# Three DMA queues in the opening, and the third chunk's additions all on GpSimd

**Trace summary.** One profiled execution on the slowest core, in us unless ns is written; L12 is line 12 of the kernel. 1 busy time (PEld: TensorE's weight loads), 2 busy tenths in 40 slices (PEclk: granted clock), 3 DMA queues, 4 the chain that ended last, 5 costly groups with the idle time before them and its releaser, 6 DMA issues.

```text
span 206.3 us, 3610 instructions; the slowest of 8 cores (201.8 to 206.3 us)
## 1 busy us (share of the span) xinstructions
PE 195.2 (95%) x1331; PEld 137.4 (67%) x1331; DVE 162.7 (79%) x271; ACT 107.8 (52%) x207; POOL 122.1 (59%) x78
## 2 busy tenths in 40 slices
PE   8859998898999999999999999999999989999993
PEld 8758457584846447864386666456555669999993
DVE  1243479899999999897995589579985798999963
ACT  2042422765448217791488488387830446695430
POOL 8620190198999983999699997724000004878540
PEclk9966999999999999999999999999999999999999
DMA  5880177387240004100000000000000000001012
GB/s 131 197 236 7 45 170 205 78 179 203 68 105 22 2 19 106 37 3 3 0 0 6 0 3 0 1 2 3 0 3 0 0 0 3 0 0 52 4 67 85
DMA packets 8449, 10.56 MB, mean 51 GB/s; under 512 B 2864, under 2 KB 5168, under 8 KB 8432
## 3 DMA queue, kind: packets, MB, share of 16 engines
q1 hardware_dynamic: 6784, 7.38, 13.5%
q0 software_dynamic: 1072, 2.89, 5.9%
q10 hardware_dynamic: 576, 0.07, 0.2%
HBM read 2.92 MB, written 1.05 MB: 19 GB/s over the span
## 4 chain that ended last, share of the span: by engine, by line
PE 70%; DVE 18%; DMA 6%; ACT 2%; issue 2%; ACTq 1%; SPq 0%; DVEq 0%
DVE mpart L909 14%; PE psum L544 12%; PE psum L594 11%; PE psum L556 10%; PE psum L631 9%; PE psum L708 5%; DMA qkvb<-in_qkv_b 5%; PE psum L571 4%; PE psum L665 3%; PE psum L522 2%; PE psum L534 2%; PE psum L644 2%; PE psum L671 2%; PE psum L717 2%; PE psum L678 2%
## 5 line engine op out<-in xcount | busy, mean ns | idle before, releaser
L756 ACT ACTIVATE probs<-psum 128x512 f32<-128x512 f32 x144 | 76.0, 624 | 38.9 <-PE psum L544 30.6
L909 DVE TENSOR_REDUCE mpart<-psum 128x1 f32<-128x512 f32 x128 | 78.1, 679 | 5.8 <-PE psum L631 5.6
L860 POOL TENSOR_TENSOR acc<-acc,probs 128x1024 f32<-128x1024 f32 x26 | 62.3, 2413 | 5.5 <-DVE acc L1060 4.1
L544 PE MATMUL psum<-qs,ks 98*128 98x512 f32 x128 | 44.8, 420 | 0.9 <-ACT probs L756 0.7
L631 PE MATMUL psum<-ks,qs 96*128 96x512 f32 x128 | 43.9, 414 | 0.3 <-DVE part_lo L955 0.3
L544 PEld LDWEIGHTS psum<-qs,ks 98*128 98x128 f32 x128 | 23.8, 189 | 12.9 <-ACT probs L756 5.0
L631 PEld LDWEIGHTS psum<-ks,qs 96*128 96x128 f32 x128 | 23.5, 189 | 11.1 <-issue 2.8
L881 POOL TENSOR_TENSOR acc<-probs 128x1024 f32<-128x1024 f32 x4 | 9.8, 2455 | 34.5 <-ACT ks L758 34.5
L556 PE MATMUL psum<-probs,vt 128*32 128x512 f32 x256 | 29.9, 596 | 0.0
L860 POOL TENSOR_TENSOR acc<-probs 128x1024 f32<-128x1024 f32 x8 | 19.0, 2379 | 10.1 <-ACT probs L756 10.1
L1060 DVE TENSOR_TENSOR acc<-acc,probs 128x1024 f32<-128x1024 f32 x14 | 19.1, 1375 | 3.6 <-POOL acc L860 2.9
(11 more groups left out here) (100 smaller groups left out, 236.8 us busy)
## 6 DMA issues: line engine op xcount, KB each, us to landing
y<-in_x SPq DMA_DIRECT2D x4, 256.0 KB, 5.3
qs<-part_hi SPq DMA_DIRECT2D x16, 64.0 KB, 2.0
qs<-part_lo SPq DMA_DIRECT2D x16, 64.0 KB, 2.0
qs<-attn SPq DMA_DIRECT2D x16, 64.0 KB, 2.0
ks<-attn POOLq DMA_DIRECT2D x8, 128.0 KB, 4.1
ks<-part_lo POOLq DMA_DIRECT2D x7, 128.0 KB, 4.3
ks<-part_hi POOLq DMA_DIRECT2D x6, 128.0 KB, 4.4
out<-attn SPq DMA_DIRECT2D x3, 256.0 KB, 2.2
```

Source lines behind the costliest of these rows:

```text
L544: mm(dst, ks[g][0:ROWS, j, blk * P:(blk + 1) * P], qs[g][0:ROWS, c, j, :], start=True, stop=True).then_inc(s_st, 1)
L756: last = nc.scalar.activation(probs[:, n % PRING, part], src, ACT.Exp)
L860: pool.tensor_tensor(a, first, probs[:, n % PRING, :], ALU.add).then_inc(s_addp, 1)
L909: last = dve.reduce_max(mpart[:, TB * j + tb, half:half + 1], filled_bank, AX.X)
```

**Old kernel.**

| | before |
|---|---|
| median of 3 runs | 209.43 us (208.21 to 224.94) |
| the profiled execution's own time | 208.34 us |
| its span, slowest core (core 7) | 206.3 us; the cores span 201.8 to 206.3 |
| TensorE busy | 195.2 us, 95% of the span |
| VectorE busy | 162.7 us, 79% |
| ScalarE busy | 107.8 us, 52% |
| GpSimd busy | 122.1 us, 59% |
| chain that ended last | TensorE 70%, VectorE 18%, DMA 6%, ScalarE 2% |
| additions of two 128x1024 tiles | GpSimd x26, mean 2413 ns; VectorE x14, mean 1375 ns, median 1225 ns |
| TensorE waiting after 20 us | 3.7 us, the longest 1.1 us, for the column maxima |
| granted clock of the cores | 0.983 (core 7) to 1.000 |

**Computes.**

```python
# layer 0: group norm of 32 groups, 8 heads of 32 channels, projection, residual
h = (g - mu) * rsqrt(var + 1e-5) * gn_w + gn_b
q, k, v = split(qkv_w @ h + qkv_b)
w = softmax((q * ch**-0.25).T @ (k * ch**-0.25), axis=-1)
y = x + proj_w @ (w @ v) + proj_b
# layer 1: one head of 32 query channels, 256 value channels
attn = softmax((Wq @ y).T @ (Wk @ y), axis=-1)
out = gamma * ((Wv @ y) @ attn.T) + y
```

**Change tried.**

- SyncE's queue loads the first half of the channels of x and then the query and key weights; ScalarE's queue loads the second half of the channels and then the value weights; GpSimd's queue loads `gavg` and the three small tensors that ScalarE's queue loaded. Only `gavg` is waited for ahead of G1. The statistics go by halves of the positions.
- A square root of one column of ones stands at the head of ScalarE's work. `affine` computes the same Newton step in another order. The projections wait for the halves of h one by one. `AWAKE` goes from 17, 10, 3, 10 to 10, 9, 2, 10.
- In the third chunk of layer 0, block 5 of both pairs of heads is added by GpSimd and no longer by VectorE.
- The last addition of y for chunks 0 to 2 of layer 1 goes from VectorE to GpSimd.
- The orders of all engines and the PSUM banks are new.

```diff
-NEWTON = 1
...
-ADDER = ("-PPPPPPT","-PPPPVPT","-PPPPVPT","-PVVVVVT")
+ADDER = ("-PPPPPPT","-PPPPVPT","-PPPPPPT","-PVVVVVT")
 PIECES = 4
 PIECE = HALF // PIECES
 CONSTS = 9
-AWAKE = (17, 10, 3, 10)
+AWAKE = (10, 9, 2, 10)
...
-    "tensor": ("F7 M4 F M4 X M6 X M S M S M S5 M5 X M3 S M2 S2 M2 S2 M S M3 S M S F S M5 X M4 S2 M S2 M2 S M2 S "
...
+    "tensor": ("F7 M4 X M4 F M6 X M S M S2 M S4 M6 X M3 S M S2 M S4 M5 S M F S M5 X M5 S2 M S2 M3 V2 S M2 S M4 "
...
-    "sync": ("Q5 T Q2 T Q3 T Q4 T Q4 T3 O5 "),
-    "gpsimd": ("K9 A46 "),
...
+    "sync": ("Q6 T2 Q3 T Q5 T Q4 T3 O5 "),
+    "gpsimd": ("K9 A48 Y3 "),
...
+    "Y": [("Y", c) for c in range(LAST)],
...
+        def load_x(eng, k, n):
+
+            cols = slice(n * HALF, (n + 1) * HALF)
+            eng.dma_start(y[:, k, cols], x_v[:, k, cols]).then_inc(s_x[k][n], 16)
+
...
         def _(sp):
-            for k in range(KT):
-                for n in range(2):
-                    sp.dma_start(y[:, k, n * HALF:(n + 1) * HALF], x_v[:, k, n * HALF:(n + 1) * HALF]).then_inc(s_x[k][n], 16)
+            for n in range(2):
+                load_x(sp, 0, n)
             w_v = qkv_wT.rearrange("(k p) o -> p k o", p=P)
             sp.dma_start(wqkv[:, :, 0:2 * C], w_v[:, :, 0:2 * C]).then_inc(s_wqk, 16)
...
-                    sp.wait_ge(s_done, c + ms.stop if c == LAST else c + 1)
+                    if c == LAST:
+                        sp.wait_ge(s_done, ms.stop)
+                    else:
+                        sp.wait_ge(s_with_y, c + 1)
...
-                    for k in range(KT):
-                        pe.wait_ge(s_x[k][1], 16)
-                        keep_awake(AWAKE[1 + k])
-                    pe.wait_ge(s_norm_const, 16 * 4)
+                    for n in range(2):
+                        pe.wait_ge(s_x[0][n], 16)
+                        keep_awake(AWAKE[1 + n])
+                    pe.wait_ge(s_gavg, 16)
                     pe.wait_ge(s_stats, 1)
                     last = mm(dst[:, 0:KT], gavg[:, :], mv[:, :, 0], start=True, stop=True)
...
-                    if splits.index(e) in (0, 2):
-                        pe.wait_ge(s_h[n], KT)
                     col = t * C + g * P
                     for k in range(KT):
+                        if splits.index(e) in (0, 2):
+                            pe.wait_ge(s_h[k][n], 1)
                         last = mm(dst, wqkv[:, k, col:col + P], h[:, k, n * HALF:(n + 1) * HALF],
                                   start=(k == 0), stop=(k == KT - 1))
...
-            for dst, src in ((gavg[:, :], gavg_in), (gnw[:, :], gn_w), (gnb[:, :], gn_b), (qkvb[:, :], qkv_b)):
-                act.dma_start(dst, src).then_inc(s_norm_const, 16)
+            for n in range(2):
+                load_x(act, 1, n)
+            w_v = qkv_wT.rearrange("(k p) o -> p k o", p=P)
+            act.dma_start(wqkv[:, :, 2 * C:3 * C], w_v[:, :, 2 * C:3 * C]).then_inc(s_wv, 16)
+            act.wait_ge(s_ones, 1)
+            nc.scalar.activation(root[:, :], ones[:, 0:1], ACT.Sqrt).then_inc(s_root, 1)
...
+            pool.dma_start(gavg[:, :], gavg_in).then_inc(s_gavg, 16)
+            for dst, src in ((gnw[:, :], gn_w), (gnb[:, :], gn_b), (qkvb[:, :], qkv_b)):
+                pool.dma_start(dst, src).then_inc(s_norm_const, 16)
             pool.wait_ge(s_ones, 1)
...
+                elif e[0] == "Y":
+                    c = e[1]
+                    wait_used(pool, ("SPREAD1", c))
+                    pool.tensor_tensor(raw1(c), raw1(c), y[:, :, c * QUARTER:(c + 1) * QUARTER], ALU.add).then_inc(s_with_y, 1)
...
-                    dve.tensor_tensor(raw1(c), raw1(c), filled_bank[:, 0:QUARTER].unsqueeze(1).to_broadcast([P, KT, QUARTER]),
-                                      ALU.mult).then_inc(s_wd, 1)
-                    wait_used(dve, e)
-                    dve.tensor_tensor(raw1(c), raw1(c), y[:, :, c * QUARTER:(c + 1) * QUARTER], ALU.add).then_inc(s_done, 1)
-                    return
+                    last = dve.tensor_tensor(raw1(c), raw1(c), filled_bank[:, 0:QUARTER].unsqueeze(1).to_broadcast([P, KT, QUARTER]),
+                                             ALU.mult)
...
+                    dve.wait_ge(s_norm_const, 16 * 3)
...
-                for i in range(NEWTON):
-                    dve.wait_ge(s_rsqrt, 2 + 2 * i)
-                    for k in range(KT):
-                        r = rstd[:, k:k + 1]
-                        step = dve.scalar_tensor_tensor(rate[:, k:k + 1], r, half_var[:, k:k + 1], r, ALU.mult, ALU.mult)
-                    step.then_inc(s_rsqrt, 1)
-                    dve.wait_ge(s_rsqrt, 3 + 2 * i)
-                    dve.scalar_tensor_tensor(rstd[:, :], rate[:, :], 1.5, rstd[:, :], ALU.add, ALU.mult).then_inc(s_rsqrt, 1)
-                dve.wait_ge(s_rsqrt, 2 + 2 * NEWTON)
+                dve.wait_ge(s_rsqrt, 2)
                 for k in range(KT):
-                    dve.scalar_tensor_tensor(aff_b[:, k:k + 1], rstd[:, k:k + 1], mean_w[:, k:k + 1], gnb[:, k:k + 1],
-                                             ALU.mult, ALU.add)
-                return dve.tensor_tensor(aff_a[:, :], rstd[:, :], gnw[:, :], ALU.mult)
+                    r = rstd[:, k:k + 1]
+                    dve.scalar_tensor_tensor(rate[:, k:k + 1], r, half_var[:, k:k + 1], r, ALU.mult, ALU.mult).then_inc(s_rsqrt, 1)
+                dve.tensor_tensor(first_a[:, :], rstd[:, :], gnw[:, :], ALU.mult).then_inc(s_rsqrt, 1)
+                dve.tensor_tensor(first_b[:, :], rstd[:, :], mean_w[:, :], ALU.mult).then_inc(s_rsqrt, 1)
+                dve.wait_ge(s_rsqrt, 6)
+                dve.scalar_tensor_tensor(first_b[:, :], rate[:, :], 1.5, first_b[:, :], ALU.add, ALU.mult).then_inc(s_rsqrt, 1)
+                dve.scalar_tensor_tensor(aff_a[:, :], rate[:, :], 1.5, first_a[:, :], ALU.add, ALU.mult)
+                dve.wait_ge(s_rsqrt, 7)
+                return dve.tensor_tensor(aff_b[:, :], first_b[:, :], gnb[:, :], ALU.add)
 
             def own_step(e):
                 what = e[0]
                 if what == "BN":
-                    k = e[1]
-                    for n in range(2):
+                    n = e[1]
+                    for k in range(KT):
                         dve.wait_ge(s_x[k][n], 16)
                         s = dve.bn_stats(bst[:, k, n, :], y[:, k, n * HALF:(n + 1) * HALF])
                     s.then_inc(s_bn, 1)
                 elif what == "AGG":
-                    dve.wait_ge(s_bn, KT)
-                    dve.wait_ge(s_norm_const, 16 * 4)
+                    dve.wait_ge(s_bn, 2)
                     dve.bn_aggr(mv[:, 0, :], bst[:, 0, :, :])
                     dve.bn_aggr(mv[:, 1, :], bst[:, 1, :, :]).then_inc(s_stats, 1)
```

More of the change, by code:

```diff
@@ L301, in attention @@
         rate = sb("rate", [P, KT])
+        root = sb("root", [P, 1])
+        first_a = sb("first_a", [P, KT])
+        first_b = sb("first_b", [P, KT])
         aff_a = sb("aff_a", [P, KT])
@@ L315, in attention @@
         s_norm_const = sem("s_norm_const")
+        s_gavg = sem("s_gavg")
+        s_root = sem("s_root")
         s_wqk = sem("s_wqk")
@@ L323, in attention @@
         s_std = sem("s_std")
-        s_h = [sem(f"s_h{n}") for n in range(2)]
+        s_h = [[sem(f"s_h{k}{n}") for n in range(2)] for k in range(KT)]
         s_w = sem("s_w")
@@ L336, in attention @@
         s_done = sem("s_done")
+        s_with_y = sem("s_with_y")
         s_keys = [[sem(f"s_keys{g}{j}") for j in range(GH)] for g in range(GROUPS)]
@@ L471, in _ @@
         def _(sp):
-            for k in range(KT):
-                for n in range(2):
-                    sp.dma_start(y[:, k, n * HALF:(n + 1) * HALF], x_v[:, k, n * HALF:(n + 1) * HALF]).then_inc(s_x[k][n], 16)
+            for n in range(2):
+                load_x(sp, 0, n)
             w_v = qkv_wT.rearrange("(k p) o -> p k o", p=P)
             sp.dma_start(wqkv[:, :, 0:2 * C], w_v[:, :, 0:2 * C]).then_inc(s_wqk, 16)
-            sp.dma_start(wqkv[:, :, 2 * C:3 * C], w_v[:, :, 2 * C:3 * C]).then_inc(s_wv, 16)
             for dst, src in ((ident[:, :], ident_in),
@@ L711, in fill_bank @@
                     _, g, q = e
-                    pe.wait_ge(s_h[q], KT)
+                    for k in range(KT):
+                        pe.wait_ge(s_h[k][q], 1)
                     pe.wait_ge(s_wv, 16)
@@ L789, in use_entry @@
                         nc.scalar.activation(h[:, 1, cols], y[:, 1, cols], ACT.Identity, bias=aff_b[:, 1:2],
-                                             scale=aff_a[:, 1:2]).then_inc(s_h[n], 1)
+                                             scale=aff_a[:, 1:2]).then_inc(s_h[1][n], 1)
                     return
@@ L817, in use_entry @@
                     nc.scalar.copy(vt1_hi[:, 2 * e[1]:2 * e[1] + 2, :], filled_bank.rearrange("p (s c) -> p s c", s=2)).then_inc(s_vhi1, 1)
-            act.wait_ge(s_norm_const, 16 * 4)
+            act.wait_ge(s_norm_const, 16 * 3)
             nc.scalar.mul(qkbs[:, :], qkvb[:, 0:4], SCALE).then_inc(s_scaled, 1)
@@ L1047, in normalise @@
```

(2 more changed lines are left out.)

**Estimate beforehand.** TensorE was taken to set the end from the first projection on, so an earlier projection start moves the end one for one. 1.7 + 0.4 + 0.7 + 0.4 = 3.2 us off 209.4 gave 206.2 us, range 203.6 to 209.2.

**Effect.** New time over old: 1.0164, so slower.

| | before | after |
|---|---|---|
| median of runs | 209.43 us (the 3 runs above) | 211.88 us (9 runs, 210.3 to 232.42) |
| nine runs of each, beside each other | four at 207.24 to 209.43 us, five at 224.94 and above | seven at 210.3 to 211.96 us, two at 225.94 and 232.42 |
| ratio after / before | | 1.0164, 95% interval 1.0122 to 1.0206 |
| the profiled execution's own time | 208.34 us | 210.33 us |
| its span, slowest core | 206.3 us (core 7) | 208.5 us (core 6) |

The change made the kernel 1.6 per cent slower, about 3.4 us.

A forecast was written before the change was run, and what follows sets the result against it.

The forecast's parts named there:

- Let the aggregation start at about 10.3 us: 1.7 us gained.: Opening: two queues for x and a third for the small tensors start the aggregation earlier than 11.92 us; 1.7 us gained.
- An earlier chain leaves the ones less time to fall behind: 0.7 us.: Before the first projection: 20 half-pass multiplications at low clock delay it 1.5 us; an earlier chain saves half, 0.7 us.
- The table loaded ahead and the shorter affine steps give 0.4 us.: Opening, between second group average and aff_a: preloaded table and shorter affine steps save some 0.4 of 2 us.
- The new orders I count as 0.4 us gained.: After the opening: the new engine orders take 0.4 us off TensorE's later waits, under 4 us in all.
- The third chunk: 120 to 150 us: two 1.2 us additions leaving VectorE were nearly hidden; GpSimd, busy 15.20 of 30 us, has room.
- The other side: Slower case, 211.5 us: first projection waits for GpSimd's transfers, memsets and weight scaling; third chunk waits for its 2.4 us additions.

**Why the prediction was wrong.**

The prediction was 206.2 us, 3.2 us faster; measured was 1.6 per cent slower (1.0164, 1.0122 to 1.0206).

**The main cause.** The larger part of the loss lies in the opening. It does bring x earlier, but the chain behind it is held between the two group averages until after 11 us, TensorE idles there for 1.1 to 3.8 us instead of 0.6 to 1.1, and its clock falls to half just ahead of the projections on six of eight cores instead of two. The first projection starts at 17.0 us at the median core instead of 15.4. With half of the memsets moved off GpSimd, each small tensor waited for by itself and four useless multiplications in the gap, the kernel was at 1.0035 times before (0.9995 to 1.0075), with its new orders still in; with none of these, and the old counts of multiplications of ones, it was at 1.0137 (1.0100 to 1.0175) on the same chip. With nine useless multiplications alone the mean span of the undisturbed cores fell from 206.7 to 204.7 us, where before had 203.4. The rest of the loss, about 1 us, comes from the new orders: alone, they took the mean span from 203.4 to 204.7 us. The core that sets the time of the profiled execution is the slowest by what the orders did to it: it starts its projections at 17.0 us like the median core, and then takes 191.5 us where the median core takes 188.7.

**"Let the aggregation start at about 10.3 us: 1.7 us gained."** The start was right and even better (7.5 to 9.8 us on the eight cores), the gain was none. Part of the 1.7 us was never there on most cores: it was read on the slowest core of before, whose aggregation started at 12.0 us, and at the median core the start went from 10.0 to 9.2. The step that failed is the unspoken one: that what follows the aggregation moves with it. Two things stood there at fixed times. One is GpSimd's 7.07 us of memsets. The four transfers pushed them from 1.48 to 4.13 us, so they end at 11.20 us, and on each core VectorE's step on two columns ended only then; it took up to 3.41 us. With half of the memsets on ScalarE it took 0.17 us on all eight cores. In before the memsets ended at 8.55 us, ahead of every aggregation, and so the page of before showed nothing of it. What the run shows is that the hold goes with the memset. The Trainium skill says of this, on its page "SBUF — State Buffer", section "Who interferes with whom", that VectorE and GpSimd share a pair of ports as an exclusive lock, and that `tensor_scalar` can run in a mode that takes it, so the second to come waits for the whole instruction; the traces agree, with 3.41 us against 0.17. The other is the small tensors. They were taken out of one wait and put into the next, a group average later, still all three behind one semaphore. Their last part landed 8.5 us after its issue on core 6, and gated four of the eight cores (11.65 to 12.73 us). Nor did the third queue bring them sooner: the last of the three took 7.0 to 9.6 us from its issue, where on seven of the eight cores of before it had taken 6.2 to 7.6.

**"An earlier chain leaves the ones less time to fall behind: 0.7 us."** Wrong in sign; the ones are TensorE's multiplications that only keep it busy. The prediction took the half clock ahead of the projections as a delay that a shorter chain would halve. What the runs show is that the low clock goes with a stretch in which TensorE stands still: the 20 half passes of ones took 2.48 us on all eight cores once nine more multiplications filled the gap, and 3.85 to 4.62 us on six of eight without them. The length of the gap alone does not decide it: two cores kept their clock after 1.9 and 2.2 us, and one lost it after 1.1. Where the changed kernel's cores kept their clock, their spans were 203.1 and 203.2 us; where not, 205.1 to 208.5. The page "TensorE: Matmul & The Clock Gate", section "The HAM clock gate", of the Trainium skill puts it as "the default state is throttled, and activity releases the throttle", between 1.2 and 2.4 GHz; the trace agrees, with a granted clock of 0.50 from 12 to 18 us on core 6, where TensorE had stood still from 8.3 to 12.1 us.

**"The table loaded ahead and the shorter affine steps give 0.4 us."** Right in direction and not worth a term: from the second group average to the last affine step it is 1.9 us in before (14.53 to 16.46) and 1.5 us on core 6 after (12.71 to 14.17), so the 0.4 us is there, and was eaten by the multiplications of ones at half clock, which ended at 17.2 us while the first half of h was ready at about 15.

**"The new orders I count as 0.4 us gained."** Wrong in sign: they cost about 1 us (187.8 to 188.7 us at the median core from the first projection to the end; 188.8 to 189.6 with the orders alone). The order of SyncE's queue lets two other transfers go ahead of the first row of maxima. The row was complete at 30.54 us on core 5 and its transfer was issued at 32.14, where before issued it 0.03 us after it was complete, and TensorE then waited 1.3 us for it, and up to 2.7 us on the slowest core. There the clock fell to half once more behind the wait, which cost another 1.25 us. The delay is 1.4 to 2.8 us on the eight cores of the changed kernel and 1.3 to 2.0 with the new orders alone; it is at most 0.3 us on every core of before and with the new opening alone. That putting the row first again would give the time back was not run.

**The third chunk** was right: GpSimd had room for the two additions, and they were nearly hidden before. TensorE was busy 29.96 of 30 us there, and had been busy 30.00.

**The other side was named, with the wrong mechanism.** The prediction feared that GpSimd's scaling of the weights would come too late, at 211.5 us. The scaled weights were ready at 13.4 us on the slowest core, 3.5 us ahead of the first projection; what came late was a step of VectorE, held by memsets that nothing waited for.

What stays open in part: with half of the memsets off GpSimd and each small tensor waited for by itself, the second group average came 1.3 us earlier at the median core (10.8 us), but the way from the first projection to the end grew from 188.7 to 189.8 us. On three of the eight cores the clock fell once more behind the wait for the row of maxima (190.2 to 190.8 us); on the others (188.9 to 190.1 us) the rest was not found. With the four multiplications added, and with the old counts, the median is 189.8 and 189.7 us as well, on a chip where a granted clock of 0.81, beginning between 23 and 27 us, was seen on six and on four of eight cores. The means over undisturbed cores come from few cores for the orders alone (14) and for the nine ones (16), and the changed kernel was timed in another session than its variants; before stood at 203.4 us beside the first four of them, and at 203.5 us over the eight cores of its own profiled execution.

**What to carry to other kernels.**

When a chain is to start earlier, list what its next steps wait for at fixed times, work of other engines on shared ports and landings included, and not only the one wait that ended last; a wait that is split is gained only if each consumer waits for its own piece. Let background memsets slip behind the issues of transfers only if nothing critical will run during them. In the order of a queue, put a small transfer that the next step waits for ahead of those that are needed later: here it stood behind two others and was issued 1.4 to 2.8 us late. And in an opening, ask of each new idle stretch of TensorE what the clock does after it: filling it with multiplications of no use was worth some 1.9 us of the mean span here.

**What the runs showed that was not expected.**

- A GpSimd memset of two partitions by 4096 elements (3.5 us each, 7.07 us for two) held a VectorE `tensor_scalar` of two columns until its end: 3.41, 3.04, 2.76 us, by when it began, against 0.17 us undisturbed. Batch statistics and their aggregation went through during the same memset at their usual 0.21 us; the steps behind the held one came in order after it.
- Tensors of 1 to 3 KB took 6.1 to 9.6 us from issue to landing on GpSimd's queue while x and the weights were being loaded, and 4.6 to 7.6 us on ScalarE's queue in before (9.8 us for the last of them on the slowest core); `gavg`, of 64 KB, took 5.9 to 8.4 us against 3.0 to 4.1. Another queue did not bring them past the traffic, it was slower. Since x moved to two queues at the same time, the queue is not isolated as the cause.
- Ones that keep the clock up cost twice when it has fallen: 22 half passes of them took 5.06 us instead of 2.72 and stood ahead of the first group average.
- The clock also fell in the middle of the kernel, behind one wait of 2.69 us, and the same steps then took 3.72 us instead of 2.47.
